# A recurrence in segments of 32 tokens with two chains, in place of 16 tokens with four

## The diff under test

Segments have 32 tokens, so a pair has 128 of them. One instruction now takes two pairs (2 x 128 = 256 columns), there are two chains, each with two banks, and the number of rounds is 2 x (12 + 32) = 88. GpSimd adds the first 16 of the 32 tokens, for two pairs at a time; VectorE adds the last 16. Line 1229, which writes the input in the order of the segments, writes runs of 16 elements in place of 32.

```diff
-LEN = 16
+LEN = 32
 SEG = HW // LEN
 WARM = 12
...
-    v = [m.sem(f"rec_v{h}") for h in H]
-    u = [m.sem(f"rec_u{h}") for h in H]
-    y = [m.sem(f"rec_y{h}") for h in H]
+    TWO = 2
+    CHAINS = range(PAIRS // TWO)
+    v = [m.sem(f"rec_v{g}") for g in CHAINS]
+    u = [m.sem(f"rec_u{g}") for g in CHAINS]
+    y = [m.sem(f"rec_y{g}") for g in CHAINS]
...
-    Ys = [quarter[:, h if h < PAIRS - 1 else Q - 1, :, :] for h in H]
-    Ws = [quarter[:, PAIRS - 1 + h, :, :] for h in H]
+    Ys = [quarter[:, 0:2, :, :], quarter[:, 2:Q:Q - 3, :, :]]
+    Ws = [quarter[:, PAIRS - 1 + TWO * g:PAIRS - 1 + TWO * (g + 1), :, :] for g in CHAINS]
     Xs = m.X[:, :].rearrange("p (h c s) -> p h s c", h=PAIRS, s=LEN)
-    bank = [[m.PS[2 * h + par][:, 0:SEG] for par in range(2)] for h in H]
-    difP = [bank[h][1] for h in H]
+    bank = [[m.PS[2 * g + par][:, 0:TWO * SEG].rearrange("p (h o c) -> p h o c", h=TWO, o=1) for par in range(2)] for g in CHAINS]
+    difP = [m.PS[PAIRS + h][:, 0:SEG] for h in H]
...
-    EARLY = 8
+    EARLY = LEN // 2
...
     def dve_step(dve, h, par, j, n, rounds):
         if after(n, 2):
             dve.wait_ge(y[h], n + rounds)
-        nc.vector.tensor_scalar(as_column(bank[h][par]), column(Ws, h, j), r.ba, None, ALU.mult).then_inc(u[h], 1)
+        nc.vector.tensor_scalar(bank[h][par], column(Ws, h, j), r.ba, None, ALU.mult).then_inc(u[h], 1)
...
-        nc.scalar.activation(state, as_column(bank[h][par]), ACT.Sigmoid, bias=r.bb).then_inc(y[h], 1)
+        nc.scalar.activation(state, bank[h][par], ACT.Sigmoid, bias=r.bb).then_inc(y[h], 1)
...
         for j in range(U):
-            for h in H:
-                step(eng, h, j % 2, j, column(Ys, h, j - 1) if j else start[:, h, 0:SEG], column(Ys, h, j), n + j, rounds)
+            for h in CHAINS:
+                step(eng, h, j % 2, j, column(Ys, h, j - 1) if j else starts(h, 0), column(Ys, h, j), n + j, rounds)
...
+    def add_step(eng, g, j):
+
+        both = Xs[:, TWO * g:TWO * (g + 1), j:j + 1, :]
+        return eng.tensor_tensor(both, both, Ys[g][:, :, j:j + 1, :], ALU.add)
...
             for j in range(EARLY):
-                for h in H:
-                    pool.wait_ge(y[h], 1 + WARM + j + 1)
-                    add(nc.gpsimd, h, j, j + 1).then_inc(s.early, 1)
+                for g in CHAINS:
+                    pool.wait_ge(y[g], 1 + WARM + j + 1)
+                    add_step(nc.gpsimd, g, j).then_inc(s.early, 1)
```

More of the change, by code:

```diff
@@ L134, in __init__ @@
         self.W = ctx.enter_context(nc.sbuf_tensor("W", [P, WN], F32))
-        self.work = ctx.enter_context(nc.sbuf_tensor("work", [P, PAIRS * (SEG + 1)], F32))
+        self.work = ctx.enter_context(nc.sbuf_tensor("work", [P, 1028], F32))
         self.small = ctx.enter_context(nc.sbuf_tensor("small", [P, 640], F32))
@@ L1318, in recurrence @@
     H = range(PAIRS)
-    v = [m.sem(f"rec_v{h}") for h in H]
-    u = [m.sem(f"rec_u{h}") for h in H]
-    y = [m.sem(f"rec_y{h}") for h in H]
+    TWO = 2
[3 more added lines that the diff above has]
+    y = [m.sem(f"rec_y{g}") for g in CHAINS]
     s = m.sems("rec", "chk", "sqr", "cnt", "sum", "flag", "early", "out", "again")
-    start = m.work.rearrange("p (h c) -> p h c", h=PAIRS)
+    start = m.work[:, 0:PAIRS * (SEG + 1)].rearrange("p (h c) -> p h c", h=PAIRS)
     Q = 2 * PAIRS
     quarter = m.YA[:, :].rearrange("p (q s c) -> p q s c", q=Q, s=LEN)
-    Ys = [quarter[:, h if h < PAIRS - 1 else Q - 1, :, :] for h in H]
-    Ws = [quarter[:, PAIRS - 1 + h, :, :] for h in H]
+    Ys = [quarter[:, 0:2, :, :], quarter[:, 2:Q:Q - 3, :, :]]
+    Ws = [quarter[:, PAIRS - 1 + TWO * g:PAIRS - 1 + TWO * (g + 1), :, :] for g in CHAINS]
     Xs = m.X[:, :].rearrange("p (h c s) -> p h s c", h=PAIRS, s=LEN)
-    bank = [[m.PS[2 * h + par][:, 0:SEG] for par in range(2)] for h in H]
-    difP = [bank[h][1] for h in H]
+    bank = [[m.PS[2 * g + par][:, 0:TWO * SEG].rearrange("p (h o c) -> p h o c", h=TWO, o=1) for par in range(2)] for g in CHAINS]
+    difP = [m.PS[PAIRS + h][:, 0:SEG] for h in H]
     cnt = m.keep(PAIRS)
@@ L1339, in recurrence, with column, starts @@
     PIECES = PAIRS * PER_PAIR
[L1341 to L1345, removed]
+    def column(buf, g, j):
+        return buf[g][:, :, bass.ds(j, 1), :]
+    def starts(g, a):
+        return start[:, TWO * g:TWO * (g + 1), a:SEG + a].unsqueeze(2)
     def dve_step(dve, h, par, j, n, rounds):
@@ L1358, in act_step @@
         act.wait_ge(v[h], n + 1)
-        nc.scalar.activation(state, as_column(bank[h][par]), ACT.Sigmoid, bias=r.bb).then_inc(y[h], 1)
+        nc.scalar.activation(state, bank[h][par], ACT.Sigmoid, bias=r.bb).then_inc(y[h], 1)
     def warm(eng, step):
         for j in range(U):
-            for h in H:
-                step(eng, h, j % 2, j + LEN - WARM, start[:, h, 1:SEG + 1], start[:, h, 1:SEG + 1], j, 0)
+            for h in CHAINS:
+                step(eng, h, j % 2, j + LEN - WARM, starts(h, 1), starts(h, 1), j, 0)
         with eng.Fori(1, WARM // U) as k:
             for j in range(U):
-                for h in H:
-                    step(eng, h, j % 2, k * U + j + LEN - WARM, start[:, h, 1:SEG + 1], start[:, h, 1:SEG + 1], k * U + j, 0)
+                for h in CHAINS:
+                    step(eng, h, j % 2, k * U + j + LEN - WARM, starts(h, 1), starts(h, 1), k * U + j, 0)
     def round_of(eng, step, n, rounds):
         for j in range(U):
-            for h in H:
-                step(eng, h, j % 2, j, column(Ys, h, j - 1) if j else start[:, h, 0:SEG], column(Ys, h, j), n + j, rounds)
+            for h in CHAINS:
+                step(eng, h, j % 2, j, column(Ys, h, j - 1) if j else starts(h, 0), column(Ys, h, j), n + j, rounds)
         with eng.Fori(1, LEN // U) as k:
             for j in range(U):
-                for h in H:
+                for h in CHAINS:
                     step(eng, h, j % 2, k * U + j, column(Ys, h, k * U + j - 1), column(Ys, h, k * U + j), n + k * U + j, rounds)
@@ L1387, in by_act @@
     def by_act(act, h, par, j, before, state, n, rounds):
-        act_step(act, h, par, state if len(state.shape) == 3 else as_column(state), n)
+        act_step(act, h, par, state, n)
     def add(eng, h, lo, hi, a=0, b=SEG):
-        return eng.tensor_tensor(Xs[:, h, lo:hi, a:b], Xs[:, h, lo:hi, a:b], Ys[h][:, lo:hi, a:b], ALU.add)
+        return eng.tensor_tensor(Xs[:, h, lo:hi, a:b], Xs[:, h, lo:hi, a:b], Ys[h // TWO][:, h % TWO, lo:hi, a:b], ALU.add)
+    def add_step(eng, g, j):
+        both = Xs[:, TWO * g:TWO * (g + 1), j:j + 1, :]
+        return eng.tensor_tensor(both, both, Ys[g][:, :, j:j + 1, :], ALU.add)
     def store(sp, before, adds):
@@ L1418, in _ @@
             pe.wait_ge(s.cnt, 1)
-            nc.tensor.matmul(m.PS[0][0:1, SEG:SEG + 1], tot, m.w("one"), start=True, stop=True).then_inc(s.sum, 1)
+            nc.tensor.matmul(m.PS[0][0:1, TWO * SEG:TWO * SEG + 1], tot, m.w("one"), start=True, stop=True).then_inc(s.sum, 1)
             general(pe, lambda: rounds(pe, lambda q: round_of(pe, by_pe, WARM + LEN + q * LEN, q + 1)))
@@ L1441, in _ @@
             for j in range(EARLY):
-                for h in H:
-                    pool.wait_ge(y[h], 1 + WARM + j + 1)
-                    add(nc.gpsimd, h, j, j + 1).then_inc(s.early, 1)
+                for g in CHAINS:
+                    pool.wait_ge(y[g], 1 + WARM + j + 1)
+                    add_step(nc.gpsimd, g, j).then_inc(s.early, 1)
         @block.vector
         def _(dve):
-            for h in H:
-                nc.vector.memset(cnt[:, h:h + 1], 0.0).then_inc(y[h], 1)
+            for g in CHAINS:
+                nc.vector.memset(cnt[:, TWO * g:TWO * (g + 1)], 0.0).then_inc(y[g], 1)
             warm(dve, by_dve)
@@ L1452, in _ @@
             for h in H:
-                dve.wait_ge(y[h], after_main)
-                dve.wait_ge(s.early, (EARLY - 1) * PAIRS + h + 1)
+                dve.wait_ge(y[h // TWO], after_main)
+                dve.wait_ge(s.early, (EARLY - 1) * len(CHAINS) + h // TWO + 1)
                 for q in range(PER_PAIR):
@@ L1459, in _ @@
             for h in H:
-                link(dve, nc.vector.tensor_tensor(difP[h], Ys[h][:, LEN - 1, :], start[:, h, 1:SEG + 1], ALU.subtract))
+                link(dve, nc.vector.tensor_tensor(difP[h], Ys[h // TWO][:, h % TWO, LEN - 1, :], start[:, h, 1:SEG + 1], ALU.subtract))
             for h in H:
@@ L1467, in _ @@
             dve.wait_ge(s.sum, 1)
-            nc.vector.tensor_scalar(m.flag[:, :], m.PS[0][0:1, SEG:SEG + 1], float(P * PAIRS * SEG), None,
+            nc.vector.tensor_scalar(m.flag[:, :], m.PS[0][0:1, TWO * SEG:TWO * SEG + 1], float(P * PAIRS * SEG), None,
                                     ALU.is_lt).then_inc(s.flag, 1)
             def again(q):
[L1472 to L1476, removed]
+                for g in CHAINS:
+                    dve.wait_ge(y[g], after_main + q * (LEN + 1))
+                    nc.vector.tensor_copy(starts(g, 1), column(Ys, g, LEN - 1)).then_inc(y[g], 1)
```

(6 more changed lines are left out.)

## The program it belongs to

```python
def _L1_ffn_ref(x, W, V, gamma, beta):
    Wx = jnp.einsum('bti,hi->bth', x, W)
    flat = Wx.reshape(B * T, H)
    mean = jnp.mean(flat, axis=0)
    var = jnp.var(flat, axis=0)
    Wx = ((flat - mean) * jax.lax.rsqrt(var + BN_EPS) * gamma + beta).reshape(B, T, H)
    Vt = V.T
    def step(yt, wx_t):
        yt = jax.nn.sigmoid(wx_t + yt @ Vt)
        return (yt, yt)
    y0 = jnp.zeros((B, H), dtype=Wx.dtype)
    _, ys = jax.lax.scan(step, y0, jnp.swapaxes(Wx, 0, 1))
    return jnp.swapaxes(ys, 0, 1)
...
t = t + _L1_ffn_ref(_ln_t(t), L1_ffn_W, L1_ffn_V, L1_ffn_gamma, L1_ffn_beta)
```

## Baseline

| | us |
|---|---|
| median of 3 | 851.33 (848.73 to 851.44) |
| the profiled execution | 851.57 |
| its span | 849.7 |
| PE busy | 731.1 (86%) |
| DVE busy | 683.4 (80%) |
| ACT busy | 505.9 (60%) |
| POOL busy | 414.1 (49%) |

### One profiled run, no edit

How to read it: one execution, slowest core, us unless ns; L and a number is a source line. 1 busy time by engine, 2 the same in 40 slices (tenths; PEclk the granted TensorE clock), 3 DMA queues, 4 the chain that set the end, 5 groups by cost and what they waited for, 6 DMA issues and landing times. The chain is left out here.

```text
span 849.7 us, 17837 instructions
## 1 busy us (share of the span) xinstructions
PE 731.1 (86%) x4266; PEld 410.9 (48%) x4266; DVE 683.4 (80%) x1937; ACT 505.9 (60%) x1116; POOL 414.1 (49%) x823
## 2 busy tenths in 40 slices
PE   6999994883489999999999997899996899986980
PEld 3666663222444334334334322677773455545870
DVE  4999996794358888989898875677775699987998
ACT  2666662234777787887787621366663255555990
POOL 3555550001256656666656662566551366660380
PEclk9999997895669999999999999799997899998995
DMA  4222110002344444444444320221210344430009
GB/s 140 72 67 74 62 38 1 1 0 99 113 125 111 115 123 111 113 123 111 112 123 109 88 51 25 88 76 74 76 61 1 141 171 173 176 133 0 1 24 373
DMA packets 40672, 78.00 MB, mean 92 GB/s; under 512 B 5424, under 2 KB 5552, under 8 KB 40496
## 3 DMA queue, kind: packets, MB, share of 16 engines
q1 hardware_dynamic: 40624, 77.46, 29.0%
HBM read 18.71 MB, written 16.78 MB: 42 GB/s over the span
## 5 line engine op out<-in xcount | busy, mean ns | idle before, releaser
L999 DVE TENSOR_TENSOR YA<-PS,YA 128x512 f32<-128x512 f32 x192 | 129.0, 675 | 13.1 <-PE PS L896 12.0
L916 PE MATMUL PS<-YA 128*64 128x512 f32 x512 | 138.4, 619 | 0.2 <-DVE YA L999 0.2
L791 POOL TENSOR_TENSOR YA<-YA 128x512 f32<-128x512 f32 x64 | 81.8, 1299 | 88.9 <-ACT YA L832 88.3
L874 ACT ACTIVATE YA<-YA,small 64x256 f32 (+1 forms) x128 | 106.9, 835 | 4.1 <-issue 1.5
L317 POOL TENSOR_TENSOR YA<-YA 128x512 f32<-128x512 f32 x64 | 66.8, 1044 | 58.6 <-DVE YA L304 31.1
L271 DVE BATCH_NORM_STATS2 YA<-PS 128x6 f32<-128x64 f32 x512 | 73.2, 216 | 25.4 <-PE PS L263 25.4
L800 POOL TENSOR_TENSOR YA<-YA 128x512 f32<-128x512 f32 x32 | 40.8, 1275 | 98.0 <-ACT YA L853 97.1
L896 PE MATMUL PS<-YA 128*128 128x512 bf16 x192 | 68.9, 389 | 9.0 <-DVE YA L999 7.6
L414 PE MATMUL PS<-YA,W 128*128 128x512 f32 (+1 forms) x128 | 67.2, 607 | 0.0
L308 ACT ACTIVATE YA<-YA,W 128x8 f32<-128x8 f32 x64 | 19.3, 301 | 73.2 <-POOL YA L291 73.2
L832 ACT COPY YA<-PS 128x512 f32<-128x512 f32 x64 | 37.5, 585 | 38.0 <-PE PS L916 35.3
(11 more groups left out here) (199 smaller groups left out, 1790.3 us busy)
## 6 DMA issues: line engine op xcount, KB each, us to landing
X<-YA SPq DMA_DIRECT2D x64, 256.0 KB, 2.3
YA<-YA SPq DMA_DIRECT2D x128, 128.0 KB, 2.4
X<-x_dram SPq DMA_DIRECT2D x32, 256.0 KB, 2.8
YA<-x_dram SPq DMA_DIRECT2D x32, 256.0 KB, 2.8
YA<-X SPq DMA_DIRECT2D x32, 256.0 KB, 2.3
x_scratch<-YA SPq DMA_DIRECT2D x32, 256.0 KB, 2.2
out_dram<-X SPq DMA_DIRECT2D x16, 512.0 KB, 5.0
W<-wpk_dram SPq DMA_DIRECT2D x1, 1032.0 KB, 6.3
```

Source lines behind the costliest of these rows:

```text
L791: nc.gpsimd.tensor_tensor(xg[q], xg[q], dup[four][q % 2], ALU.mult).then_inc(s.xgp, 1)
L874: ins = nc.scalar.activation(tst[two][odd * C:(odd + 1) * C, :].rearrange("p (r h c) -> p c r h", h=2, c=C)[:, :, :, h], Yr[q, cols(a, C), ...
L916: mm = nc.tensor.matmul(moP[h * C:(h + 1) * C, :], mw("WE")[:, e * C:(e + 1) * C], xg[2 * e + h], start=False, stop=(e == E // 2 - 1), ski ...
L999: nc.vector.tensor_tensor(xg[q], gbP[q % 2][:, :], dup[four][q % 2], ALU.mult).then_inc(s.xgd, 1)
```

## Forecast, written ahead of the run

The prediction took the series of matmul and sigmoid in two chains to bound the recurrence: 4 + 53 = 57 us, 5.5 more than before, plus 0.6 at the tail, so 851.3 + 6 = 857.3 us, range 852.5 to 862.

## Measured

The kernel now needs 2.0% more time.

| | before, us | after, us |
|---|---|---|
| median of the timed runs | 850.58 (848.73 to 851.44, 4 runs) | 868.01 (865.65 to 869.39, 4 runs) |
| the profiled execution | 851.57 | 865.65 |
| its span | 849.7 | 863.7 |

The ratio is 1.0205, with a 95% interval of 1.0172 to 1.0238. The kernel became slower by 17 us, about 11 us more than forecast. The profiled execution of after is the fastest of its four; the two profiled spans lie 14.0 us apart.

A forecast was written before the change was run, and what follows sets the result against it.

The forecast's parts named there:

- TensorE sets the pace before, and the chain of matmul and sigmoid after: In the recurrence, two chains need an estimated 1.27 us for two rounds, against 0.86 us of TensorE work.
- The matmul's part of a step is 0.59 us and the sigmoid's 0.47: Recurrence step at full clock: second matmul record starts 0.21 us after the first and lasts 0.379; the sigmoid takes 0.474.
- The two hand-overs take 0.2 us together: Recurrence step: passing between matmul and sigmoid and back costs 0.2 us, from 1.27 us seen at half clock against 1.06 explained.
- All steps at full clock cost the same 1.27 us: Recurrence after the half-clock start: 42 steps of 1.27 us each, 53 us.
- The way to a gain that the prediction names: Recurrence: hand-overs hidden and records overstating latency, a 1.0 us step, stage 46 us, kernel 846.5 us; faster given 0.08.
- About 4 us at half clock, then full clock: Start of the recurrence: about 4 us at half clock cover the first two steps and a bit.
- The lower clock might return with TensorE two thirds busy (5%): Recurrence: TensorE is granted the lower clock again, about 1.8 us a step, kernel 880 us; chance 5%.
- The first addition starts later, relative to the last sigmoid, by 0.6 us: Tail: first addition starts 0.6 us before the last sigmoid ends, before 1.24; tail length kept, plus 0.6 us.
- GpSimd's early additions fit: Main part of the recurrence: GpSimd's 32 early additions, about 1 us each, fit into its longer duration.

## Review

### Why the prediction was right in direction and too small in size

The forecast was 857.3 us, 852.5 to 862.0, slower with a chance of 0.80. The kernel took 868.0 against 850.6 before: slower by 2.05% (1.72% to 2.38%). The range was missed by 6 us. The mechanism, a pace set by two chains in place of an engine, was forecast and found; what failed is the length of a chain's step.

**The main cause.** The change leaves two independent chains where there were four. A step of a chain is a matmul and then a sigmoid, in series, and it lasts longer than the engines need for the work of two chains. Before, four chains kept TensorE at its own pace, 0.43 us a round. With two, a step of both chains takes 1.32 us without a loop's addresses and on average 1.60 us with them, against 0.86 of TensorE's work, so 44 steps last 67.2 us where 112 rounds lasted 51.5. It is shown from both sides. With the kernel before brought to two chains in flight, its instructions and operands unchanged, the recurrence went from 51.5 to 81.5 us and the kernel to 878.6. With the changed kernel's matmul made independent of the preceding sigmoid in its main part, so that it no longer computes the recurrence, the rounds behind the first main step went from 48.7 us to 31.9, and the kernel to 849.2.

Point by point:

- *TensorE sets the pace before, and the chain of matmul and sigmoid after.* Right. The matmul records in 5 us fell from 25 to 16 and then 12 to 14, and ScalarE and VectorE fell below 4 us busy in 5. That TensorE was the limit before does not follow from its being busy in all of every 5 us, since ScalarE was as well. It follows from the pace: rounds came 0.85 us apart at half TensorE clock (sigmoids at 776.21 and 777.06 us) and 0.43 at full. ScalarE was only just quicker: two sigmoids in a row took 0.89 us, so they can start 0.42 apart. The 0.43 itself comes from 16 matmul records in 3.62 us; the eight VectorE rows that the prediction divides give 0.45.
- *The matmul's part of a step is 0.59 us and the sigmoid's 0.47.* The sigmoid is right (474 ns). The matmul's part is too small: the two records of a dependent matmul took 0.67 us in the last step before the loop and 0.71 in the looped ones. The prediction took their distance from the kernel before, where TensorE never waited and the second record started 0.216 us after the first. The record itself lasted 379 ns there, so an instruction that waits for its result waits 163 ns longer than the next record does. By the Trainium skill, "TensorE: Matmul & The Clock Gate", section "Single matmul latency", the formula (398 + N) / 2.4 for a warm bf16 matmul gives 379 ns for N = 512. The trace agrees roughly: the 192 bf16 matmuls of 512 columns in an earlier stage of the kernel before have a median of 389 ns and a least of 376. A record of 256 fp32 columns has about the length of one of these.
- *The two hand-overs take 0.2 us together.* Right without the loop's addresses: 1.32 - 0.67 - 0.47 = 0.18. In the looped steps they took 0.38 (0.13 from matmul to sigmoid, 0.25 from sigmoid to matmul).
- *All steps at full clock cost the same 1.27 us.* This is the step that failed: the sum has no term for computed addresses. 28 of the 32 main steps lie in a loop whose operand addresses come from registers. There the engines' sequencers compute them between the wait and the instruction, in the chain: the gap from sigmoid to weight load grew from 0.12 to 0.25 us, the time from weight load to sigmoid from 0.73 to 0.85, and the end of each iteration of four steps added 0.1. The 28 steps took 44.7 us, 1.60 each in place of 1.27. Of these 9 us of the miss, 7.5 are the step's growth inside the loop, from 1.33 to 1.60. The rest, and 0.8 us in the steps ahead of the loop, is the matmul's part, 0.06 us too small in each of 41.5 steps: 2.4 us together. The way to a gain that the prediction names, a step of 1.0 us because records overstate latency, did not show either. With the looped steps written out, the step was 1.33 us and the kernel 859.9, inside the forecast range; the same edit on the kernel with four chains gained nothing (850.98 against 849.92, ratio 1.0008). The rows for it stood in the trace before: the sequencers' FUSED_REGOPS rows of 46 ns on matmul and sigmoid, 48 each, one for each looped main round. The prediction does not mention them. By the Trainium skill, "Perfetto Trace Analysis", section "Sequencer Loop", a sequencer reads one instruction after the other, puts those for its engine into a queue and executes control instructions itself. The trace after agrees for FUSED_REGOPS, which has a row of its own on the sequencer, 60 ns at 805.24 us, between the end of the matmul at 805.22 and the start of the sigmoid at 805.35.
- *About 4 us at half clock, then full clock.* About right: the clock rose at 776.5 us, 4.1 us after the first matmul, and the first 2.5 steps took 4.6 us. *The lower clock might return with TensorE two thirds busy (5%).* It did not: 1.00 in every window from 780 us to the end of the recurrence, also with 3.5 of 5 us busy.
- *The first addition starts later, relative to the last sigmoid, by 0.6 us.* About right: it started 0.4 us before the last sigmoid's end where before it was 1.2, and the tail grew by 0.9 us. The additions themselves became slower, too, 1.15 in place of 1.00 us at the median; this did not lengthen the tail, as both kernels end 23.3 us after their first store.
- *GpSimd's early additions fit.* Right: they ended at 817.6, 22 us ahead of the last sigmoid.

The sum, re-done: 4.6 us for the first 2.5 steps, 17.9 for 13.5 steps of 1.32 to 1.33, 44.7 for 28 of 1.60, together 67.2; forecast were 57. With the tail's 0.9 that is 16.6 us more than before. The timed medians lie 17.4 apart. The profiled executions lie only 14.1 apart, since in the profiled one of after the recurrence began 2.6 us earlier; why, stays open.

### What to carry to other kernels

Before merging independent chains to save instructions, compare one chain's step, from one matmul to the next of the same chain with all hand-overs, with the busy time of the limiting engine per step times the number of chains: a step of 1.32 us wants more than two chains of 0.43 us each. Four hid it here; three come to 1.29, just short by this sum, and were not tried. When a kernel turns from engine-bound to chain-bound, work that used to be hidden can enter the path. Here it was address computation and the loop's ends, 7 of the 17 us; look for the sequencer rows of the looped instructions and try the loop written out if they are there. And count instructions in a window instead of trusting busy time: TensorE showed 4.99 of 5 us busy while doing 16 matmul records in place of 25.

### What the runs showed that had not been expected

- Addresses from registers cost about 0.12 us at each hand-over between matmul and sigmoid, 0.25 us a step, and the end of that loop 0.1 us more, where the instruction waits for the one before it. With four chains, writing the same loop out gained nothing. A loop with fixed addresses for matmul and sigmoid, that of the warm-up, cost nothing even with two chains: its steps took 1.32 us, like those outside it.
- VectorE's residual addition of 512 elements a partition took 1.00 us with 64 bytes between neighbours in X and 1.15 us with 128 bytes (medians); GpSimd's of 256 elements took 0.98 and then 0.90. The stride does not explain either alone. With 128 bytes VectorE's took 1.09 us in the changed kernel with its main part written out and 1.06 with its matmul made independent; with 64 bytes it took 1.04 in the kernel before with two chains in flight, and GpSimd's took 0.90 there. The causes stay open.
